# Gates of a mixer projected first, its norm applied at the PSUM exits, ternary rows quantised without their root, and ones rows sent later

### Which function is being tuned?

```python
x = x + _L0_xattn_ref(_layernorm(x), ctx_2048, ctx_2048)   # causal, 16 heads, 4096 keys
x = x + _L0_attn_ref(_layernorm(x), ...)                   # the mixer
x = x + _L0_ffn_ref(_layernorm(x), ...)                    # the ternary MLP
...
# mixer, _forward
z, xBC, dt_raw = proj[:, :, :D_INNER], ..., ...            # proj = x @ in_proj_w.T, D_INNER = 1024
...                                                        # conv + silu of xBC, SSD scan -> y
y = y * jax.nn.silu(z)
rms = jnp.sqrt(jnp.mean(y * y, axis=-1, keepdims=True) + 1e-05)
y = y / rms * norm_w
return y @ out_proj_w.T
# ternary MLP; bit_linear quantises rows to 8 bits by their peak, weights to -1, 0, 1 by their mean
h = jax.nn.silu(bit_linear(x, w_gate)) * bit_linear(x, w_up)   # 2048 wide
h = rms_norm(h, ln_weight)
return bit_linear(h, w_down)
```

### What was edited?

The ones rows of each key stack go out after the third quarter of keys (first stack) and the fifth (second), each with a semaphore of its own, and TensorE's wait for the next group's keys asks for fewer quarters in the middle turns. In the mixer four of eight gate half rows are projected ahead of xBC; the norm's weight is applied as a factor per partition when turned rows leave PSUM, and the reciprocal root as a factor per row in the residual add. In the ternary MLP GpSimd multiplies each bank by ln_weight, squares and peaks are taken per bank, the scale follows from peak and root (the root cancels), and the first two tiles of rows are quantised and turned while the gates of the others run.

```diff
             sp.wait_ge(ones_set, 1)
-            for kst in KST:
-                sp.dma_start(kst[SPLIT:P, :, :]..., ones_row[SPLIT:P, :]...).then_inc(k_ones, 16)
 ...
                     stack_queries(sp, QMID, 1)
+                if n in (INNER - 2, INNER):
+                    kst = KST[n // INNER]
+                    sp.dma_start(kst[SPLIT:P, :, :]..., ones_row[SPLIT:P, :]...).then_inc(k_ones[n // INNER], 16)
 ...
-                    quarters = (g + 1) * INNER + (INNER if not start else 2)
-                    for stacked in k_stacked:
-                        pe.wait_ge(stacked, STACKED // 2 * quarters)
+                    quarters = (2, 1) if not masked else (2, 2)
+                    if start:
+                        quarters = (1, 1)
+                    for stacked, more in zip(k_stacked, quarters):
+                        pe.wait_ge(stacked, STACKED * ((g + 1) * (INNER // 2) + more))
 ...
# mixer_project, TensorE and ScalarE
+            for n in range(4):
+                gates(n)
             for m in range(XBC_T):
 ...
+            for n in range(4, 2 * TILES):
+                gates(n)
 ...
-                if m % 2:
-                    round_slice(m // 2)
+                if m < 4:
+                    gate(m)
+                else:
+                    round_slice(m - 4)
 ...
# mixer_out, VectorE (ScalarE takes the odd banks in the same way, ahead of its squares and roots)
-            for t in range(TILES):
-                dve.wait_ge(root_done, t + 1)
-                nc.vector.reciprocal(rinv[:, t:t + 1], root[:, t:t + 1]).then_inc(scaled, 1)
-                dve.wait_ge(scaled, t + 1)
-                nc.vector.scalar_tensor_tensor(Y[:, t, :], Y[:, t, :], rinv[:, t:t + 1], w["norm_w"][:, :], ...)
             for n in range(0, NC, 2):
                 dve.wait_ge(y_turned, n + 1)
-                nc.vector.tensor_copy(YT[:, n, :], ps[:, n % 4, :]).then_inc(y_placed[0], 1)
+                nc.vector.tensor_scalar(YT[:, n, :], ps[:, n % 4, :], w["norm_w"][:, n:n + 1], None, ALU.mult)\
+                    .then_inc(y_placed[0], 1)
+            dve.wait_ge(root_done, TILES)
+            nc.vector.reciprocal(rinv[:, :], root[:, :]).then_inc(scaled, 1)
 ...
-                nc.vector.tensor_tensor(k.X[:, t, :], k.X[:, t, :], ps[:, 4 + t, :], ALU.add).then_inc(x_added, 1)
+                nc.vector.scalar_tensor_tensor(k.X[:, t, :], ps[:, 4 + t, :], rinv[:, t:t + 1], k.X[:, t, :], ...)
 ...
# ternary_forward, GpSimd
+            for n in range(N):
+                t, cols = chunk(n)
+                pool.wait_ge(h_done, n + 1)
+                nc.gpsimd.tensor_tensor(HW[:, t, cols], H[:, n % 4, :], lnw[:, cols], ALU.mult).then_inc(h_weighted, 1)
# ternary_forward, VectorE
+            for n in range(N):
+                gate(n)
+                if n >= 2:
+                    peak_of(n - 2)
+                if n == 8:
+                    sum_squares(0)
+                if n == 10:
+                    scales(0)
+                    quantise(0)
+                if n == 12:
+                    quantise(1)
+                if n == 14:
+                    place(0)
+            place(1)
 ...
# ternary_forward, ScalarE: gate(n), square(n - 1); roots(0) at n == 9, place(0) at n == 14
# ternary_forward, TensorE
+            for n in range(N):
+                gate_up(n)
+                if n == 13:
+                    turn(0)
+            turn(1)
+            pe.wait_ge(h_done, N)
+            down(0)
+            down(1)
+            for t in range(2, TILES):
                 turn(t)
+                down(t)
```

More of the change, by code:

```diff
@@ L250, in cross_attention_stage @@
     k_mid_done = k.sem("k_mid_done")
-    k_ones = k.sem("k_ones")
+    k_ones = [k.sem(f"k_ones{i}") for i in range(2)]
     k_stacked = [k.sem(f"k_stacked{i}") for i in range(2)]
@@ L350, in _ @@
             sp.wait_ge(ones_set, 1)
-            for kst in KST:
-                sp.dma_start(kst[SPLIT:P, :, :].rearrange("p j (a n) -> p (j a) n", n=BANK),
-                             ones_row[SPLIT:P, :].unsqueeze(1).broadcast_to([P - SPLIT, GH * KBLK, BANK]))\
-                    .then_inc(k_ones, 16)
             for n in range(2 * INNER - 1):
@@ L365, in _ @@
                     stack_queries(sp, QMID, 1)
+                if n in (INNER - 2, INNER):
+                    kst = KST[n // INNER]
+                    sp.dma_start(kst[SPLIT:P, :, :].rearrange("p j (a n) -> p (j a) n", n=BANK),
+                                 ones_row[SPLIT:P, :].unsqueeze(1).broadcast_to([P - SPLIT, GH * KBLK, BANK]))\
+                        .then_inc(k_ones[n // INNER], 16)
                 if n == INNER - 2:
@@ L780, in _ @@
             turn_maxima(0)
-            pe.wait_ge(k_ones, 32)
+            pe.wait_ge(k_ones[0], 16)
             group(0, 0, True, True)
+            pe.wait_ge(k_ones[1], 16)
             with nc.tensor.Fori(0, GROUPS // 2 - 1) as pair:
@@ L828, in mixer_stage @@
             "skip": k.sb(ctx, "skip", [P, MH]),
-            "norm_w": k.sb(ctx, "mix_norm_w", [P, INNER_D]),
+            "norm_w": k.sb(ctx, "mix_norm_w", [P, INNER_D // P]),
             "out_w": k.sb(ctx, "out_w", [P, INNER_D // P, D]),
@@ L895, in loads @@
                 src = a[name]
-                if name in ("skip", "norm_w"):
+                if name == "skip":
                     src = src.broadcast_to([P, src.shape[1]])
@@ L928, in _, with gates @@
             mm.then_inc(dt_ready, 1)
+            def gates(n):
+                t, half = n // 2, n % 2
+                if n >= 4:
+                    pe.wait_ge(z_done, n - 3)
+                for c in range(DC):
+                    mm = nc.tensor.matmul(ps[:, 4 + n % 4, :], k.UT[:, c, t * P:(t + 1) * P],
+                                          IW[:, c, half * BANK:(half + 1) * BANK],
+                                          start=c == 0, stop=c == DC - 1)
+                mm.then_inc(z_ready, 1)
+            for n in range(4):
+                gates(n)
             for m in range(XBC_T):
@@ L974, in _, with gate @@
             act.wait_ge(pads_zeroed, 1)
+            def gate(n):
+                act.wait_ge(z_ready, n + 1)
+                nc.scalar.activation(SZ[:, n // 2, (n % 2) * BANK:(n % 2 + 1) * BANK], ps[:, 4 + n % 4, :],
+                                     ACT.Silu).then_inc(z_done, 1)
             for m in range(XBC_T):
@@ L990, in _ @@
                                  CV[:, m % 2, :, :], ACT.Silu).then_inc(xc_done, 1)
[L991 to L996, removed]
+            for n in range(4, 2 * TILES):
+                gate(n)
+                for i in range((n - 4) * (EARLY - XBC_T + 4) // 4, (n - 3) * (EARLY - XBC_T + 4) // 4):
+                    round_slice(XBC_T - 4 + i)
             act.wait_ge(early_rounded, EARLY)
@@ L1339, in mixer_out @@
     scaled = k.sem("y_scaled")
-    weighted = k.sem("y_weighted")
     y_turned = k.sem("y_turned")
@@ L1357, in _ @@
                 nc.vector.tensor_tensor(Y[:, t, :], Y[:, t, :], SZ[:, t, :], ALU.mult).then_inc(gated, 1)
-            for t in range(TILES):
-                dve.wait_ge(root_done, t + 1)
-                nc.vector.reciprocal(rinv[:, t:t + 1], root[:, t:t + 1]).then_inc(scaled, 1)
-                dve.wait_ge(scaled, t + 1)
-                nc.vector.scalar_tensor_tensor(Y[:, t, :], Y[:, t, :], rinv[:, t:t + 1], w["norm_w"][:, :],
-                                               ALU.mult, ALU.mult).then_inc(weighted, 1)
             for n in range(0, NC, 2):
                 dve.wait_ge(y_turned, n + 1)
-                nc.vector.tensor_copy(YT[:, n, :], ps[:, n % 4, :]).then_inc(y_placed[0], 1)
+                nc.vector.tensor_scalar(YT[:, n, :], ps[:, n % 4, :], w["norm_w"][:, n:n + 1], None, ALU.mult)\
+                    .then_inc(y_placed[0], 1)
+            dve.wait_ge(root_done, TILES)
+            nc.vector.reciprocal(rinv[:, :], root[:, :]).then_inc(scaled, 1)
+            dve.wait_ge(scaled, 1)
             clip_slices(k, dve, EARLY, 3 * SLICES, None, w_clipped)
@@ L1370, in _ @@
                 dve.wait_ge(projected, t + 1)
-                nc.vector.tensor_tensor(k.X[:, t, :], k.X[:, t, :], ps[:, 4 + t, :], ALU.add).then_inc(x_added, 1)
+                nc.vector.scalar_tensor_tensor(k.X[:, t, :], ps[:, 4 + t, :], rinv[:, t:t + 1], k.X[:, t, :],
+                                               ALU.mult, ALU.add).then_inc(x_added, 1)
             dve.wait_ge(x_added, TILES)
@@ L1375, in _ @@
         def _(act):
+            for n in range(1, NC, 2):
+                act.wait_ge(y_turned, n + 1)
+                nc.scalar.activation(YT[:, n, :], ps[:, n % 4, :], ACT.Copy, scale=w["norm_w"][:, n:n + 1])\
+                    .then_inc(y_placed[1], 1)
             for t in range(TILES):
@@ L1382, in _ @@
                                      scale=1.0 / INNER_D).then_inc(root_done, 1)
-            for n in range(1, NC, 2):
-                act.wait_ge(y_turned, n + 1)
```

(113 more changed lines are left out.)

### What does the profiler show before the change?

How to read it: one execution, slowest core, us unless ns; L and a number is a source line. 1 busy time by engine, 2 the same in 40 slices (tenths; PEclk the granted TensorE clock), 3 DMA queues, 4 the chain that set the end, 5 groups by cost and what they waited for, 6 DMA issues and landing times. The chain is left out here.

```text
span 1426.6 us, 24464 instructions
## 1 busy us (share of the span) xinstructions
PE 1187.7 (83%) x8247; PEld 673.1 (47%) x8250; DVE 879.4 (62%) x1312; ACT 580.9 (41%) x706; POOL 432.0 (30%) x231
## 2 busy tenths in 40 slices
PE   1889989898899997598885575499999698887998
PEld 0244545454455554244553222278888443653443
DVE  3977767677677762484766448366767517666442
ACT  1066656566576564354322054243556110531001
POOL 3366867586677675003600000100000210000000
PEclk9999999999999998799557887799999799999999
DMA  9745555455543112422300000245544305000000
GB/s 223 198 139 164 159 155 155 130 160 147 156 146 111 47 39 87 202 93 71 101 30 0 11 20 0 109 160 203 176 155 169 119 0 244 3 1 1 1 0 30
DMA packets 78017, 146.78 MB, mean 103 GB/s; under 512 B 10736, under 2 KB 48624, under 8 KB 72304
## 3 DMA queue, kind: packets, MB, share of 16 engines
q1 hardware_dynamic: 75568, 144.32, 31.5%
q10 hardware_dynamic: 2368, 1.31, 0.5%
HBM read 115.71 MB, written 1.05 MB: 82 GB/s over the span
## 5 line engine op out<-in xcount | busy, mean ns | idle before, releaser
L515 DVE TENSOR_REDUCE MX<-ps 128x512 f32 x448 | 293.8, 690 | 116.9 <-PE ps L670 96.0
L438 POOL TENSOR_TENSOR PS<-PR 128x1024 f32<-128x1024 f32 x128 | 302.1, 2375 | 135.9 <-ACT PR L577 135.2
L577 ACT ACTIVATE PR<-ps 128x1024 f32<-128x1024 f32 x256 | 251.8, 1023 | 147.1 <-PE ps L695 124.1
L670 PE MATMUL ps<-KST,QST 96*128 96x512 bf16 (+1 forms) x448 | 163.6, 396 | 27.0 <-issue 9.3
L695 PE MATMUL ps<-QST,KST 128*128 (+1 forms) x1024 | 164.0, 280 | 2.7 <-ACT PR L577 2.1
L708 PE MATMUL ps<-PR,V 128*32 128x256 f32 x2048 | 137.2, 385 | 0.0
L695 PEld LDWEIGHTS ps<-QST,KST 128*128 (+1 forms) x1024 | 100.2, 99 | 51.4 <-issue 11.3
L1783 ACT CAST HIGH<-RAW 128x2048 fp32r<-128x2048 f32 x31 | 59.2, 1911 | 85.8 <-PE ps L1729 50.4
L670 PEld LDWEIGHTS ps<-KST,QST 96*128 (+1 forms) x448 | 44.5, 99 | 90.7 <-issue 55.2
L1848 DVE TENSOR_TENSOR LOW<-RAW,HIGH 128x2048 fp32r<-128x2048 f32 x31 | 71.1, 2292 | 24.0 <-ACT HIGH L1783 24.0
L708 PEld LDWEIGHTS ps<-PR,V 128*32 128x32 f32 x2048 | 54.3, 109 | 64.5 <-issue 36.2
(11 more groups left out here) (358 smaller groups left out, 1951.8 us busy)
## 6 DMA issues: line engine op xcount, KB each, us to landing
KF<-in_ctx_t SPq DMA_DIRECT2D x32, 512.0 KB, 4.0
V<-in_ctx_v SPq DMA_DIRECT2D x64, 256.0 KB, 2.9
RAW<-in_mem_t SPq DMA_DIRECT2D x16, 1024.0 KB, 4.8
RAW<-in_mem SPq DMA_DIRECT2D x16, 1024.0 KB, 4.8
KST<-KHI SPq DMA_DIRECT2D x252, 64.0 KB, 2.0
ABS<-in_ternary SPq DMA_DIRECT2D x24, 512.0 KB, 4.5
KST<-KMID SPq DMA_DIRECT2D x128, 64.0 KB, 2.2
XN<-in_ternary SPq DMA_DIRECT2D x12, 512.0 KB, 3.5
```

Source lines behind the costliest of these rows:

```text
L438: nc.gpsimd.tensor_tensor(PS[:, i, :], PR[:, 2 * (i % 2), :], PR[:, 2 * (i % 2) + 1, :], ALU.add)\
L515: nc.vector.reduce_max(MX[:, j, q, bass.ds(2 * it + blk, 1)], ps[:, ROW_BANK[n], :], AX_X).then_inc(row_maxed, 1)
L577: nc.scalar.activation(PR[:, i % 4, :].rearrange("p (a n) -> p a n", a=2), ps[:, 2 * (i % 2):2 * (i % 2) + 2, :], ACT.Exp).then_inc(probs_ ...
L670: mm = nc.tensor.matmul(ps[:, bank, :], QST[0:SPLIT, bass.ds(g, 1), j, q * P:(q + 1) * P].rearrange("p g t -> p (g t)"), kst[0:SPLIT, j, b ...
```

### What were the times without the change?

| what | value |
|---|---|
| median time | 1430.95 us |
| the profiled execution's own time, and its span | 1428.32 us, 1426.6 us |
| mean granted TensorE clock | 0.916 |
| TensorE busy | 1187.7 us (83%) |
| VectorE busy | 879.4 us (62%) |
| ScalarE busy | 580.9 us (41%) |
| GpSimd busy | 432.0 us (30%) |
| last residual add of the cross attention, the mixer, the ternary MLP ends | 563.6, 802.9, 902.4 us |

### Faster or slower?

The kernel now needs 3.5% less time.

The changed kernel took 1381.14 us (median of four runs, 1379.57 to 1385.17) against 1431.57 us before (the three runs above and a fourth): a ratio of 0.9654, 95% interval 0.963 to 0.9677, so it is faster. It is 50 us by the medians and 48.8 us by the spans of the two profiled executions, 1377.8 against 1426.6 us.

A forecast was written before the change was run, and what follows sets the result against it. No single engine was taken to bound the changed stretches: each has a serial chain beside an idle engine, and four gains add, 7 + 10 + 8 + 20 = 45 us, giving 1386 us, range 1368 to 1403.

The forecast's parts named there:

- the start: Cross attention start: without ones rows ahead, SyncE reaches query stacks about 5 us sooner; 7 us gained in all.
- Projections: Mixer projections: half the gates, 13.8 us, fill TensorE's 10.95 us gap before the third projection; 10 us gained.
- Output: Mixer output: transposes start once rows are gated, at 759 instead of 767.5; projection hides squares, roots, clips; 8 us.
- Ternary MLP: Ternary layer: GpSimd weights, two rows' quantisation stays in the loop, half the rows turned earlier; 20 us, least certain term.
- the loop of gates: Ternary MLP: 16 gate pairs need 28 us, last evacuated at 872.4; with GpSimd weighting, loop end put at 860.
- the tail: Ternary MLP after the gate loop: 30 us before, loses about 10, since half of the rows are turned earlier.
- The way to slower: Mixer stretches of 29.80, 27.63, 27.70 us double to about 170 at half PE clock; end near 1471 us; slower 0.03.

### Why the time fell in the range although one term had the wrong cause

The forecast was 1386 us (1368 to 1403), and 1381.14 was measured. Its sum was 7 us at the start of the cross attention, 10 in the mixer's projections, 8 in its output and 20 in the ternary MLP; the traces have 15.4, 9.6, 9.1 and 17.5, and -3.0 in a place that it did not look at. That 45 us came so near to 48.6 is partly luck: 8.4 us too little at the attention and 1.1 at the output stand against 3.0, 2.5 and 0.4 too much elsewhere.

**Main cause.** Four independent serial chains became shorter, and all four lay on the path to the end, since the layers run one after the other. Put alone into the kernel before, the ternary MLP gave 20.5 us, the new order of projections 6.9 and the new output stage 6.8; with the wait for the next group's keys put back as it was, the changed kernel took 1397.84 us and so lost 16.7 of its 50 us (19.0 if each is counted from the runs of the kernel before beside it).

**The step that failed: the start.** The forecast said that ones rows sent later would bring the first scores forward and that the relaxed wait would only keep this from being lost. The first scores did start 5.6 us sooner (29.30 instead of 34.92), but the second transfer of ones was moved in front of the key stacks that the first group of heads waits for. These took 8.82 us to issue, and TensorE waited 4.9 us: the first row scores started at 75.58 us, before at 75.52. With the ones put back in front and the relaxed wait kept, these stacks issued in 4.95 us again, the attention ended 1.4 us later, and the kernel took 1383.88 us, 2.7 more. The wait is what counted. Before, each middle turn of a group asked for all four quarters of the next keys, though its row scores read the second or third. That cost seven waits, 8.3 us, and matmuls at a lower granted clock (0.95 or 0.97 in five of seven groups, after the change in two): from 75.5 us to the last group's end the changed kernel gained 15.3 us, 8.3 in these waits and about 6.9 in TensorE's busy time (401.7 us in the groups before, 394.9 after). The forecast put this wait at nothing of its own, and no row of it stood under the forecast.

**Projections: right in size, by two misses that cancel.** Half the gates, 13.8 us, were to fill 10.95 us of idle time, and with two roundings and a clip behind the last gate 10 us were to remain; 9.6 did. The gap was filled. But the two roundings (2.17 us) and the clip (1.23 us) kept TensorE idle for 4.50 us before the scan, where it had idled 0.94, so its idle time fell by only 7.4 us. The other 2.4 us stood in no term: the ten projections of xBC, 36.8 us busy before, at a granted clock of 0.93 in the 29.64 us behind the gap, took 34.3 us at 1.00. And the 4.50 us had a second price that was not seen: the scan's opening ran at a granted clock of 0.74 and took 13.1 us instead of 10.1. With four matmuls that nobody reads put in that gap it took 10.1 again.

**Output: right.** The transposes were to start once rows are gated, not once they are normalised. They did, with 3.35 us of waiting instead of 11.06; the 27.70 us of projection hid squares, roots and clips, and the last adds still waited for TensorE. 8 us were forecast, 9.1 measured.

**Ternary MLP: right in kind, 2.5 us too high.** GpSimd was to weigh the banks, so that VectorE quantises only two tiles of rows in the loop of gates, and half of the rows were to be turned early. The forecast gave 12 us to the loop of gates and 10 to the tail, which is 22, and put 20. The loop went from 54.3 to 44.7 us (9.6), the tail from 30.0 to 22.0 (8.0). In the tail the third product with the down weights waited 2.32 us for placed rows and then took 5.31 us, where the fourth took 3.61: their granted clocks were 0.67 and 1.00.

**The way to slower did not come.** The forecast's rival was half clock in the three long stretches of the mixer. They ran at a granted clock of 1.00: 34.50 us for ten projections, 13.90 for four half rows of gates, 27.70 for the output. What fell behind the new order was the short opening of the scan, to 0.74.

### What carries over to other kernels?

Ask of every wait what the next instructions really read: a wait that asks for one quarter too many costs little each time, but it comes back in every loop, and here TensorE paid for it twice, in idle time (11.4 us with the old wait put back) and in matmuls at a lower clock (9.0 us). A transfer moved off the head of a queue has to go somewhere; look up who stands behind it in the new place before counting the gain. Stages that run strictly one after the other can be costed each by itself, and the sum held here within a few us. Inside one stage it did not: late ones brought the attention's end forward by 1.4 us with the relaxed wait and put it back by 4.5 with the old one.

### What did the runs show of the hardware?

A short idle time of TensorE can cost more than itself. After 4.50 us without a matmul the scan's opening ran at a mean granted clock of 0.74, in part at the lower level of 1.2 GHz instead of 2.4, and lost 3.0 us; with matmuls in the gap it ran at 1.00. The Trainium skill, "TensorE: Matmul & The Clock Gate", section "HAM oscillation — how this bites in real kernels", describes this of waits for DMA between bursts of matmuls, which throw the clock back to half, and advises to restructure so that the array stays warm. The traces agree: with the old wait put back, 11.4 us of waits for key stacks came with 9.0 us of longer busy time of the same matmuls.

VectorE can be held up by GpSimd with no semaphore between them. A cast of 128x8 values took 0.19 us before; in the changed kernel it came while GpSimd subtracted key parts, and the two ended together:

```profile
67.18 2.12 POOL L424 TENSOR_TENSOR KMID<-KF,KHI 128x1024 bf16<-128x1024 f32 x1
...
67.56 1.78 DVE L528 CAST MT<-M 128x8 bf16<-128x8 f32 x1
```

It took 1.78 us, and TensorE's transposes of the maxima waited for it; here that is hidden, since the key stacks came later still. In the two other kernels with late ones the same cast fell into the same subtraction and took 1.29 and 0.79 us, again ending with it; in the five with the ones in front it ran beside nothing of GpSimd's and took 0.18 or 0.19. A larger case stands at the kernel's start: VectorE's four normalisations of 128x512 took 7.97 us in the changed kernel, beside GpSimd's casts and subtractions of the first keys, and 1.92 us where they were nearly done when GpSimd began (the ones put back in front). The Trainium skill, "GPSIMD Engine Reference", section "1. Specifications", says that GpSimd shares its SBUF interfaces with VectorE, with contention for VectorE's two-port modes and for instructions with two SBUF inputs. The rows agree that the two engines get in each other's way, by a factor of nine on a tiny instruction; whether this cast, which reads one tensor, ran in a two-port mode, no trace here shows.

Two waits of 3.6 to 5.4 us before row scores, put down to issue, stand at the start of two groups in every kernel of this study (9.3 us together before, 8.0 after). What they are is open.
